# Second layer's attention: one ring of three pairs of banks, rounds of 8, 8 and 2 blocks, two projections side by side

### What is the reference?

```python
def _L1_attn_ref(x, qkv, out_w, rpe_bias):
    q, k, v = jnp.einsum('bsx,xMnd->Mbnsd', x, qkv)
    a = jnp.einsum('bnsd,bntd->bnst', q, k) * q.shape[-1] ** (-0.5)
    cum = jnp.cumsum(rpe_bias[:, :s], axis=-1)
    rel = jnp.arange(s)[:, None] - jnp.arange(s)[None, :]
    bias = jnp.where(rel >= 0, cum[:, jnp.clip(rel, 0)], PAD)
    a = jax.nn.softmax(a + bias, axis=-1)
    mix = jnp.einsum('bnst,bntd->bnsd', a, v)
    return jnp.einsum('bnsd,ndx->bsx', mix, out_w)
```

### What was edited?

Six banks are three pairs A, B, C, with one bank of a pair for each head (scores) or each half of the rows (turns). Scores go to B, A, B in three rounds; turns go to A, C, C. The turns of a step, before cut by the two query tiles (8-e blocks for each head, then 2(e+1) blocks of both), are cut into 8 blocks of the one head, 8 of the other, and the last block of both. For that the normalising goes head by head. In steps e = 2 and 3 the lower query tile's scores are made ahead of the shorter rest of the upper one. Of the two half projections of a step the second moves ahead of the value products and gets a bank of its own, C1.

```diff
-    turned_units = [[(PT[:, n * UNIT:n * UNIT + CH], PT[:, n * UNIT + CH:(n + 1) * UNIT]) for n in (0, 1)],
-                    [(PT[:, 2 * UNIT:2 * UNIT + CH], PT[:, 2 * UNIT + CH:3 * UNIT]),
-                     (PT[:, 3 * UNIT:3 * UNIT + CH], w1[:, 3 * UNIT:3 * UNIT + UNIT - CH])]]
+    turned_first = [[PT[:, n * T:(n + 1) * T] for n in (2 * s, 2 * s + 1)] for s in range(2)]
+    turned_last = [w1[:, 3 * UNIT + s * 2 * P:3 * UNIT + (s + 1) * 2 * P] for s in range(2)]
...
-    pS = [ph.ps(f"S{i}") for i in range(NB)]
-    pT = [ph.ps(f"T{h}") for h in range(2)]
+    nmax, first_max = ph.sb("nmax", [P, E, HG, 2]), ph.sb("firstmax", [P, E, HG])
+    rsum, rinv = ph.sb("rsum", [P, E, HG, 2]), ph.sb("rinv", [P, E, HG, 2])
+    pA, pB, pC = ([ph.ps(f"{n}{h}") for h in range(2)] for n in "ABC")
+    pS = (pB, pA, pB)
+    pT = (pA, pC, pC)
...
+    def wide_first(e):
+        return (0, 1, 2) if e < 2 else (0, 2, 1)
+
+    def place(step, c, u):
+        return step * R + wide_first(step % E).index(c) * HG + u
+
+    def turned(step, u, k):
+        return turned_first[step % 2][u][:, k * P:(k + 1) * P] if k < TT else turned_last[step % 2][:, u * P:(u + 1) * P]
+
+    def half(step, r, h):
+        v = turned_first[step % 2][r] if r < 2 else turned_last[step % 2]
+        return (v.rearrange("p (j h q) -> p j h q", h=2, q=QH)[:, :, h, :],
+                pT[r][h][:, 0:(TT if r < 2 else 2) * QH].rearrange("p (j q) -> p j q", q=QH))
...
-                for part in range(2):
-                    pool.wait_ge(r_inv, step * 2 + part + 1)
-                    for u in range(HG):
+                for u in range(HG):
+                    pool.wait_ge(r_inv, step * 2 + u + 1)
+                    for part in range(2):
                         v = soft_tile(step, u, part)
-                        pool.tensor_scalar(v, v, rinv[:, e, part, u:u + 1], 1.0, ALU.mult, ALU.mult).then_inc(n_sb, 1)
+                        pool.tensor_scalar(v, v, rinv[:, e, u, part:part + 1], 1.0, ALU.mult, ALU.mult).then_inc(n_sb, 1)
...
+                c = wide_first(step % E)[n]
...
-                    k = step * R + c * HG + u
-                    half = slice(u * D, (u + 1) * D)
-                    pe.wait_ge(s_sb, k + 1)
-                    pe.matmul(pS[k % NB][:, 0:hi - lo], Qf[half, s, i * P:(i + 1) * P], Kf[half, s, lo:hi],
+                    head = slice(u * D, (u + 1) * D)
+                    if n == 0 and step:
+                        pe.wait_ge(s_sb, step * R - 1 + u)
+                    elif n == 1 and step >= 2:
+                        pe.wait_ge(t_sb_a, (step - 2) * ROUNDS + 1)
+                        pe.wait_ge(t_sb_d, (step - 2) * ROUNDS + 1)
+                    elif n == 1 and step:
+                        pe.wait_ge(s_sb, HG + u + 1)
+                    elif n == 2:
+                        pe.wait_ge(s_sb, step * R + u + 1)
+                    pe.matmul(pS[n][u][:, 0:hi - lo], Qf[head, s, i * P:(i + 1) * P], Kf[head, s, lo:hi],
                               start=True, stop=True).then_inc(s_ps, 1)
...
             def turn(step, r):
-                pe.wait_ge(n_sb, step * 4 + (1, 2, 4)[r])
-                pe.wait_ge(t_sb_a, step * ROUNDS + r + 1)
-                pe.wait_ge(t_sb_d, step * ROUNDS + r + 1)
-                at = 0
-                for u, c in turn_parts(r):
-                    v = soft(step, u, c)
-                    for j in range(v.shape[1] // P):
-                        for h in range(2):
-                            rows = slice(h * QH, (h + 1) * QH)
-                            ins = pe.transpose(pT[h][:, at:at + QH], v[rows, j * P:(j + 1) * P], G["ident"][rows, rows])
-                        at += QH
+                pe.wait_ge(n_sb, step * 4 + (2, 4, 4)[r])
+                if r == 0 and step + 1 < ALL:
+                    pe.wait_ge(s_sb, (step + 1) * R + 2 * HG)
+                elif r == 0:
+                    pe.wait_ge(t_sb_a, (step - 1) * ROUNDS + 1)
+                    pe.wait_ge(t_sb_d, (step - 1) * ROUNDS + 1)
+                elif r == 2 or step:
+                    pe.wait_ge(t_sb_a, step * ROUNDS + (0, 0, 2)[r])
+                    pe.wait_ge(t_sb_d, step * ROUNDS + (0, 0, 2)[r])
+                blocks = [(r, k) for k in range(TT)] if r < 2 else [(0, TT), (1, TT)]
+                for j, (u, k) in enumerate(blocks):
+                    for h in range(2):
+                        rows = slice(h * QH, (h + 1) * QH)
+                        ins = pe.transpose(pT[r][h][:, j * QH:(j + 1) * QH], units[step % 3][u][rows, k * P:(k + 1) * P],
+                                           G["ident"][rows, rows])
                 ins.then_inc(t_ps, 1)
...
                     turn(step, 0)
                     scores(step + 2, 0)
+                    if e == 0 and it + 1 < IT:
+                        pe.wait_ge(q_sb, it * 2 + 3)
+                    elif e == 1 and it + 1 < IT:
+                        pe.wait_ge(k_sb, it * 2 + 3)
+                    elif e == 2 and it + 1 < IT:
+                        pe.wait_ge(v_sb, it * 2 + 3)
+                    elif e == 3 and it:
+                        pe.wait_ge(x_sb, it * 2 - 1)
                     turn(step, 1)
                     scores(step + 2, 1)
                     scores(step + 2, 2)
                     turn(step, 2)
                     if e == 0 and it + 1 < IT:
-                        pe.wait_ge(q_sb, it * 2 + 3)
-                        project(it + 1, 0, 1)
+                        if it == 1:
+                            pe.wait_ge(v_sb, 4)
+                        elif it:
+                            pe.wait_ge(x_sb, it * 2 - 2)
+                        project(pP, it + 1, 0, 1)
                     elif e == 1 and it + 1 < IT:
-                        pe.wait_ge(k_sb, it * 2 + 3)
-                        project(it + 1, 1, 1)
+                        pe.wait_ge(q_sb, it * 2 + 4)
+                        project(pP, it + 1, 1, 1)
                     elif e == 2 and it + 1 < IT:
-                        pe.wait_ge(v_sb, it * 2 + 3)
-                        project(it + 1, 2, 1)
+                        pe.wait_ge(k_sb, it * 2 + 4)
+                        project(pP, it + 1, 2, 1)
                     elif e == 3 and it:
-                        pe.wait_ge(x_sb, it * 2 - 1)
-                        output(it - 1, 1)
-                    if step:
-                        values(step - 1)
+                        pe.wait_ge(v_sb, min(it * 2 + 4, IT * 2))
+                        output(pP, it - 1, 1)
+                    pe.wait_ge(t_sb_d, (step + 1) * ROUNDS)
                     if e == 0 and it + 1 < IT:
                         if b == B - 1:
                             pe.wait_ge(wk_ok, g + 2)
-                        pe.wait_ge(q_sb, it * 2 + 4)
-                        project(it + 1, 1, 0)
+                        project(pC[1], it + 1, 1, 0)
                     elif e == 1 and it + 1 < IT:
                         if b == B - 1:
                             pe.wait_ge(wv_ok, g + 2)
-                        pe.wait_ge(k_sb, it * 2 + 4)
-                        project(it + 1, 2, 0)
+                        project(pC[1], it + 1, 2, 0)
                     elif e == 2 and it:
-                        pe.wait_ge(v_sb, min(it * 2 + 4, IT * 2))
-                        output(it - 1, 0)
+                        output(pC[1], it - 1, 0)
                     elif e == 3 and it + 2 < IT:
                         if b == B - 2:
                             pe.wait_ge(wq_ok, g + 2)
-                        if it:
-                            pe.wait_ge(x_sb, it * 2)
-                        else:
-                            pe.wait_ge(v_sb, 4)
-                        project(it + 2, 0, 0)
+                        project(pC[1], it + 2, 0, 0)
+                    if step:
+                        values(step - 1)
             values(ALL - 1)
...
                     copy(step, 0)
                     exponential(step + 1, 0, 0)
                     copy(step, 1)
+                    exponential(step + 1, 1, 0)
+                    copy(step, 2)
                     exponential(step + 1, 0, 1)
-                    copy(step, 2)
-                    for u in range(HG):
...
+                    order = wide_first((step + 2) % E)
                     copy(step, 0)
                     for u in range(HG):
-                        bias(step + 2, 0, u)
+                        bias(step + 2, order[0], u)
                     copy(step, 1)
+                    bias(step + 2, order[1], 0)
+                    copy(step, 2)
+                    bias(step + 2, order[1], 1)
+                    inverse(step + 1, 0)
                     for u in range(HG):
-                        bias(step + 2, 1, u)
-                    inverse(step + 1, 0)
-                    copy(step, 2)
-                    for u in range(HG):
-                        bias(step + 2, 2, u)
+                        bias(step + 2, order[2], u)
```

(143 more changed lines are left out.)

38 lines of the change are left out of this document (8 added, 30 removed).

### What does the profiler show before the change?

One profiled execution on the slowest core, in us unless ns is written; L12 is line 12 of the kernel. 1 busy time (PEld: TensorE's weight loads), 2 busy tenths in 40 slices (PEclk: granted clock), 3 DMA queues, 4 the chain that ended last, 5 costly groups with the idle time before them and its releaser, 6 DMA issues. The chain is left out here.

```text
span 2445.7 us, 51189 instructions
## 1 busy us (share of the span) xinstructions
PE 2184.2 (89%) x19252; PEld 1326.0 (54%) x19252; DVE 1706.7 (70%) x5121; ACT 1279.9 (52%) x2752; POOL 943.2 (39%) x1175
## 2 busy tenths in 40 slices
PE   5579999998999999999999798799999996898886
PEld 2446667995666666766666675433333333333333
DVE  7656665674666677666666545599998964598896
ACT  2236665564666666666666533156666674423322
POOL 2026665663667743555433214011111110044462
PEclk9679999998999999999999979689999998999998
DMA  6311111313011100000000007201111100000000
GB/s 170 113 47 36 32 33 51 86 36 139 19 34 17 35 5 2 19 2 19 2 2 2 2 28 228 63 21 43 45 36 36 39 21 36 0 1 0 9 9 17
DMA packets 77909, 93.77 MB, mean 38 GB/s; under 512 B 10145, under 2 KB 56242, under 8 KB 76002
## 3 DMA queue, kind: packets, MB, share of 16 engines
q1 hardware_dynamic: 64178, 77.23, 10.5%
q0 software_dynamic: 13488, 13.28, 2.7%
HBM read 54.55 MB, written 35.53 MB: 37 GB/s over the span
## 5 line engine op out<-in xcount | busy, mean ns | idle before, releaser
L1073 ACT ACTIVATE WA<-a_E 128x1024 f32<-128x1024 f32 (+1 forms) x320 | 283.0, 939 | 128.7 <-PE a_E L1006 70.5
L536 PE MATMUL a1b_S<-a1b_Kf,a1b_Qf 64*128 64x512 f32 (+3 forms) x1152 | 281.0, 514 | 1.6 <-DVE a1b_firstmax L741 1.4
L464 POOL TENSOR_SCALAR WA<-WA,a1b_rinv 128x1024 f32<-128x1024 f32 (+3 forms) x192 | 142.2, 752 | 264.8 <-DVE a1b_rinv L756 264.4
L986 PE MATMUL a_S<-a_KS,a_QS 54*128 54x512 bf16 (+3 forms) x768 | 202.0, 352 | 37.6 <-DVE a_mx L1108 26.9
L748 DVE COPY a1b_PT<-a1b_T 128x512 f32<-128x512 f32 (+6 forms) x336 | 145.5, 445 | 122.7 <-PE a1b_T L549 122.1
L674 ACT COPY a1b_PT<-a1b_T 128x512 f32<-128x512 f32 (+6 forms) x336 | 127.9, 395 | 160.5 <-PE a1b_T L549 157.0
L568 PE MATMUL a1b_O<-a1b_PT,WA 128*64 128x128 f32 x2976 | 210.8, 277 | 0.0
L568 PEld LDWEIGHTS a1b_O<-a1b_PT,WA 128*64 128x64 f32 x2976 | 187.8, 137 | 40.0 <-ACT WA L674 17.5
L464 POOL TENSOR_SCALAR XR<-XR,a1b_rinv 128x896 f32<-128x896 f32 (+5 forms) x192 | 141.3, 747 | 125.2 <-DVE a1b_rinv L756 125.1
L986 PEld LDWEIGHTS a_S<-a_KS,a_QS 54*128 54x128 bf16 x768 | 53.5, 94 | 204.5 <-DVE a_mx L1108 92.7
L1024 PE MATMUL a_O<-WA,V 128*9 128x512 f32 (+3 forms) x1536 | 159.7, 504 | 0.1
(11 more groups left out here) (443 smaller groups left out, 5280.1 us busy)
## 6 DMA issues: line engine op xcount, KB each, us to landing
WA<-in_w SPq DMA_DIRECT2D x8, 1024.0 KB, 9.0
a_QS<-qstack SPq DMA_DIRECT2D x32, 216.0 KB
a_KS<-kstack SPq DMA_DIRECT2D x32, 216.0 KB
a1b_tb<-tab SPq DMA_DIRECT2D x12, 512.0 KB
qstack<-f_parts SPq DMA_DIRECT2D x24, 256.0 KB
kstack<-f_parts SPq DMA_DIRECT2D x24, 256.0 KB
f_slots<-f1r_zrows SPq DMA_DIRECT2D x9, 516.0 KB
f1t_xs<-f_slots SPq DMA_DIRECT2D x9, 516.0 KB, 7.2
```

Of the source, the lines that this page charges most:

```text
L464: pool.tensor_scalar(v, v, rinv[:, e, part, u:u + 1], 1.0, ALU.mult, ALU.mult).then_inc(n_sb, 1)
L536: pe.matmul(pS[k % NB][:, 0:hi - lo], Qf[half, s, i * P:(i + 1) * P], Kf[half, s, lo:hi], start=True, stop=True).then_inc(s_ps, 1)
L986: ins = pe.matmul(pS[(at + half) % SB][:, lo:lo + n], QS[s][ROW[half], pair, i * P:(i + 1) * P], KS[s][ROW[half], pair, c * CH:c * CH + n] ...
L1073: act.activation(PT[q % NP][:, :, 0:w], pE[q % 2][:, :, 0:w], ACT.Exp).then_inc(e_sb, 1)
```

### How fast was the old version?

| what | of before |
|---|---|
| median of three runs | 2445.22 us |
| the profiled execution | 2447.45 us, span 2445.7 us |
| TensorE matmul busy | 2184.2 us, 89% |
| VectorE, ScalarE, GpSimd busy | 70%, 52%, 39% |
| score matmuls of tag a1 | start at 149.1 to 398.6 us |
| score matmuls of tag a1b | start at 587.4 to 1374.8 us |
| 1200 to 1300 us: PE, DVE, ACT, POOL busy | 99.78, 65.39, 64.24, 35.79 us |
| granted clock there | 1.00 |

### What was expected?

The prediction took TensorE to set the pace, with time to win where it waits inside a step. Its terms summed to 0.6 to 0.9 us an iteration, 19 to 29 us over 32, say 23: 2422 us, range 2403 to 2447.

### What happened to the run time?

The edit saved 2.1% of the run time.

The kernel after takes 2391.24 us (median of four runs, 2389.06 to 2395.25), the one before 2445.03 us beside it: ratio 0.9787, 95% interval 0.9774 to 0.9799, some 54 us less. The prediction had said 2422 us and 2403 to 2447 us. The profiled execution after has a span of 2393.4 us (2445.7 us before).

The account below looks back on a forecast made before the run.

Parts of the forecast that it names:

- little from e = 0 and e = 2: Steps e = 0 and e = 2: little gain, as the last turn still waits for VectorE behind copies and bias passes.
- e = 1, "0.3 us" for the narrow scores last: Step e = 1: the narrow score matmul replaces the wide one that comes last and waits for VectorE; 0.3 us gained.
- e = 3, "0.3 to 0.5 us" for the earlier output projection: Step e = 3: output projection some 2 us earlier, second turn gets its own pair; 0.3 to 0.5 us gained.
- The way to the other side: First turn delayed by GpSimd or wider copies: 1 us an iteration gives 2477 us, more likely 0.3 us, 2455; slower 0.15.

### Why was the prediction wrong, and where it was right?

The direction was right (faster was forecast with 0.72), the size was not: 23 us were forecast and 54 us came. An iteration of this attention has four steps, e = 0 to 3; each turns (transposes) scores in three rounds, makes two half projections and one group of value products.

The main causes of the measured outcome are two parts of equal size. First, both half projections of a step stand side by side, so TensorE leaves a full-array group once in a step and not twice. With the second one put back behind the value products, each step took 0.19 to 0.20 us more and the kernel 2411.92 us, 20.7 us more than the changed kernel. Second, the six half projections at the start of each of the two calls go to four banks and no longer wait for one. With one bank again the changed kernel took 2411.38 us, 20.1 us more; and with that start alone the old kernel took 2424.55 us, 19.1 us less. In the second call's start less than half of the gain is waiting (3.7 us of pauses); the other 4.5 us are TensorE's clock, granted at 0.50 for the whole old start and at 0.76 in the mean of the new one.

- *The step that failed: "little from e = 0 and e = 2".* The prediction expected nothing much from two of the four steps. It took e = 0, already cut in 8, 8 and 2 blocks, as the shape that all steps would get, and 8.24 us as its length. It became 8.02 us. The waits up to the last turn did stay (the projection begins 3.99 us after the first turn before and after), but the order behind it changed, and the sum had no term for that. It is worth 0.2 us in each step, 0.8 of the 1.12 us that an iteration gained (33.35 to 32.23): in e = 0 two projections apart took 1.06 us each up to the next group of loads, and side by side 1.92 us together.
- *The other missing term: the start.* The change sends six projections through four banks in place of one, and the profile before shows 14.0 us between the first emptying and the first score in each call. The prediction has no term for it. It gave 17.5 us in the profile (14.0 to 4.8 and to 5.7 us).
- *e = 1, "0.3 us" for the narrow scores last: right mechanism, size 0.2 us.* With the old order of scores e = 1 took 8.26 instead of 8.06 us, and only this step changed.
- *e = 3, "0.3 to 0.5 us" for the earlier output projection: mis-sized.* The wait got shorter, but it was hardly on the path. The step that was read, 8.53 us with the second turn's loads idle for 1.30 us, is one of only four such among 19 values; there VectorE also makes an addition for the collecting of the expert results, ahead of its copy. In the others the loads were idle for 0.70 to 0.78 us, and for 0.53 us after the change, and the projection behind the last turn came only 0.05 us earlier (4.05 and 4.00 us after the first turn). Those steps took 8.30 us and went to 8.06 us, 0.2 us of which is the order of the projections. With the start, the order of the scores and the order of the projections all put back, e = 3 took 8.25 us and e = 1 8.47 us: about 0.05 us in each is what the banks and the cut gave. So the terms that the prediction did price came to 0.3 us an iteration and not 0.6 to 0.9, some 10 us in 32; the 23 us were too much for them and too little for the whole.
- *The way to the other side*, that GpSimd's later normalising would delay the first turn, didn't come: in the kernel after the first turn's loads begin 0.43 us after the last value loads, as the products allow, and most steps repeat to 0.02 us. The collecting of the expert results still holds up one stretch near 920 us, by 3.8 us after and 3.5 us before.

Of the 54 us, the single undoings account for 20.7 (side by side), 20.1 (start) and 2.6 (score order); all three together undo 48.0, and 4.4 us stay for the ring of banks, the cut and the copies (5.4 us by the length of the two calls in the profiles).

The Trainium skill, "TensorEngine Tiling (Array Packing)", section Key Properties, says that changing the tiling mode drains TensorE. The runs agree: with the same matmuls in all, a further end of a full-array group cost 0.19 us, and a further end of a group of value products (tiles of 128 x 64), cut in two around a projection, 0.15 us. That the array is empty in that time is argued from the loads that stand idle there, not measured.

### What carries over to other kernels?

Where TensorE is the pace-setter, count in each period how often it goes from one tile of weights (here 128 x 128, 128 x 64, 64 x 128) to another, and put groups of one tile side by side. Here the second projection got a bank of its own for that; whether one bank would have done was not tried. Price the start of each call by itself: a chain of projection and emptying through one bank costs a wait for each link, here also half the clock while it lasts, and banks that the steady state uses later are free then. When a step's length is read from a trace, read it in several iterations, and check the part of it that the order of work touches, not only the part with visible waits.

### What did the runs show of the hardware?

- Going from one kind of matmul to another cost TensorE 0.15 to 0.20 us each at full clock. Eight loads of 128 x 128 took 0.89 us when a full-array group followed, and 1.09 us when turns or value products did. Value products (128 x 64) took 0.055 us a load and 0.15 us for each group. An estimate for the turns (64 x 128), which no run changed in number: in the kernel before, a round of 16 took 0.67 us up to the projection (1127.49 to 1128.16) and one of 4 took 0.30 us (1136.11 to 1136.41), that is 0.03 us a turn and about 0.17 us besides.
- Between turns and scores, both with weights of 64 x 128, no such pause shows: the scores' loads begin 0.49 us after the first of 16 turns (1105.26 and 1105.75 in the kernel after), 0.03 us a turn and nothing besides.
- A start with pauses of 0.68 to 0.87 us between projections of 2.1 us was granted half the clock, 1.2 GHz, for all its 14 us (0.50); with the pauses gone the mean was 0.76, and the load of one block fell from 0.34 to 0.19 us within the start.
